# Stacked first-layer state, the second layer's first products in the first layer's tail, D times x from the copy, and the gate product on another engine

## What was changed

In the first layer the state of 8 heads, before 64 rows by 512 columns, becomes 128 rows by 256 columns, heads 4 to 7 under heads 0 to 3. Its products are cut in two halves, a second copy of C is made for the lower rows by one more Silu, and the decays of the state are copied into the stacked form. In the same layer the low half of the MLP's input (`h2T_low`) moves from behind the fourth convolution to behind the third. The last two passes of the first layer take in the second layer's projections, convolutions, Silus and first row forms of step 0. D times x is computed from the copy of x in SBUF and not from PSUM, and the bank's next user waits for the copy alone. The second layer's gate product goes from GpSimd to VectorE, behind the update of the state.

```diff
+        CC = sb("Ct", [P, T])
+        Ct, C2 = CC[0:64, :], CC[64:P, :]
+        exs = sb("exs", [P, CH * 4])
...
-        S, S1 = SS[0:64, :], SS[:, 0:2 * P]
+        S1 = SS[:, 0:2 * P]
...
+            s0.zs.wait_ge(sp, STEPS - 1, CH)
+            nT_stored.wait_ge(sp, 0, 16)
+            load_hT(0)
+            xn_sig.wait_ge(sp, STEPS - 1, CH)
+            x1_stored.wait_ge(sp, 0, 16)
+            load_x1(0)
...
-            def gated1(i, c):
-
-                q = c % 2
-                s1.y0.wait_ge(pool, i, c + 1)
-                s1.zs.wait_ge(pool, i, c + 1)
-                g.tensor_tensor(yb[:, q, :], yb[:, q, :], zs[:, q, :], ALU.mult).then_inc(s1.yg.sem, 1)
...
-                gated1(*divmod(n, CH))
...
+            def second_c(L, s, i):
+                n, cp = L.state, L.cpart
+                s.t1.wait_ge(act, i, 0)
+                a.activation(C2[0:n, :], s.u_buf[cp:cp + n, 4, :], ACT.Silu).then_inc(s.c2.sem, 1)
...
+            def raw1(i, j):
+                blk, n = (j - 1) % 5, 5 * i + j
+                p = bank[(2 if i else 0) + n % 2]
+                act.wait_ge(s1.head_full[n % 2], n // 2 + 1)
+                if n == 0:
+                    s0.g_full.wait_ge(act, STEPS - 1, CH)
+                    s0.c2.wait_ge(act, STEPS - 1, 1)
+                    s0.halo.wait_ge(act, STEPS - 1, 5)
+                if j == 0:
+
+                    front1(act, "xt", CH * (i - 1) - 1)
+                    front1(act, "inter", CH * (i - 1) - 1)
+                    s1.g_full.wait_ge(act, i - 2, CH)
...
+
+            def silu1(i, j):
+                blk = (j - 1) % 5
+                ub, cb = UB[i % 2], CB[i % 2]
+                s1.u.wait_ge(act, i, j + 1)
+                if i == 0 and j == 0:
+                    s0.t1.wait_ge(act, STEPS - 1, CH)
...
+
+            def chunk1(i, c):
+                q, n = c % 2, CH * i + c
+                p = front1(act, "z", n)
+                if n == 0:
+                    for last in (s0.yg, s0.xs, s0.xdt, s0.xd, s0.y0):
+                        last.wait_ge(act, STEPS - 1, CH)
+                s1.yg.wait_ge(act, i, c - 1)
+                a.activation(zs[:, q, :], p[:, :], ACT.Silu).then_inc(s1.zs.sem, 1)
+                p = front1(act, "xt", n)
+                s1.xs.wait_ge(act, i, c - 1)
+                s1.y0.wait_ge(act, i, c - 1)
+                a.activation(Xsb[:, q, :], p[:, :], ACT.Copy).then_inc(s1.xsb.sem, 1)
+                s1.xsb.wait_ge(act, i, c + 1)
+                for k in range(NH1):
+                    ins = a.activation(XD[:, q, P * k:P * (k + 1)], Xsb[:, q, P * k:P * (k + 1)], ACT.Copy,
+                                       scale=W[1]["D"][:, k:k + 1])
+                ins.then_inc(s1.xd.sem, 1)
...
+                if f is None:
+                    raw1(0, 2)
+                    raw1(0, 3)
...
                 if b is not None:
                     h2T_copies()
+                if f is None:
+                    raw1(0, 4)
...
+                    second_c(L, s, f)
                     chunk(L, s, f, 0)
                 for c in range(CH):
                     if b is not None:
                         for j in LATE_UPS[c]:
                             up(b, j)
+                    if f is None:
+                        silu1(0, c)
+                        if c + 1 == CH:
+                            silu1(0, 4)
...
+                elif f is not None:
+                    raw1(0, 0)
+                else:
+                    chunk1(0, 0)
...
+                elif f is not None:
+                    raw1(0, 1)
...
-                a.activation(Xsb[:, q, :], p[:, :], ACT.Copy).then_inc(s1.xsb.sem, 1)
-                for k in range(NH1):
-                    ins = a.activation(XD[:, q, P * k:P * (k + 1)], p[:, P * k:P * (k + 1)], ACT.Copy,
-                                       scale=W[1]["D"][:, k:k + 1])
-                ins.then_inc(s1.xd.sem, 1)
...
+                for half in range(2):
+                    rows = slice(64 * half, 64 * (half + 1))
+                    ch.put(v.tensor_copy(exs[rows, :].rearrange("p (c h) -> p c h", c=CH),
+                                         s.ex_buf[rows, 2, 0:n].rearrange("p (c h) -> p c h", c=CH)
+                                         [:, :, 4 * half:4 * half + 4]))
+                ch.see(dve)
                 s.S.wait_ge(dve, i, 0)
-                v.tensor_scalar(S[:, :], S[:, :], flags[0:64, bass.ds(i, 1)], None,
-                                ALU.mult).then_inc(s.S.sem, 1)
+                v.tensor_scalar(S1, S1, flags[:, bass.ds(i, 1)], None, ALU.mult).then_inc(s.S.sem, 1)
...
-                s3 = S[:, :].rearrange("p (h e) -> p h e", h=nh)
-                ch.put(v.tensor_tensor(s3, s3, ex3[0:n, 2, :].unsqueeze(2).to_broadcast([n, nh, hp]), ALU.mult))
+                s3 = S1.rearrange("p (h e) -> p h e", h=nh // 2)
+                ch.put(v.tensor_tensor(s3, s3, exs[:, 4 * c:4 * c + 4].unsqueeze(2).to_broadcast([P, nh // 2, hp]),
+                                       ALU.mult))
...
-                v.tensor_tensor(S[:, :], S[:, :], p[0:n, :], ALU.add).then_inc(s.S.sem, 1)
+                v.tensor_tensor(S1, S1, p[:, 0:2 * P], ALU.add).then_inc(s.S.sem, 1)
...
+            def conv1(i, j):
+                blk, ub, w = (j - 1) % 5, UB[i % 2], W[1]["conv"]
+                s1.xb.wait_ge(dve, i, 2 * (j + 1))
+                for k in range(3):
+                    ins = v.scalar_tensor_tensor(out=ub[:, blk, :], in0=xbuf[:, blk, k:k + T],
+                                                 scalar=w[:, blk, k:k + 1], in1=ub[:, blk, :], op0=ALU.mult,
+                                                 op1=ALU.add)
+                    if k < 2:
+                        op(ins)
+                    else:
+                        ins.then_inc(s1.u.sem, 1)
...
-                    for j in range(4):
+                    for j in range(3):
                         conv(L, s, f, j, dve0)
                         keep_halo(L, s, f, j)
                 if b is not None:
                     h2T_low()
+                if f is None:
+                    for j in range(5):
+                        conv1(0, j)
                 if f is not None:
-                    conv(L, s, f, 4, dve0)
-                    keep_halo(L, s, f, 4)
+                    for j in range(3, 5):
+                        conv(L, s, f, j, dve0)
+                        keep_halo(L, s, f, j)
                 if f is not None:
-                    start(L, s, f)
+                    start(L, s, f, dve0)
...
+                def gated1():
+                    s1.zs.wait_ge(dve, i, c + 1)
+                    s1.y0.wait_ge(dve, i, c + 1)
+                    v.tensor_tensor(yb[:, q, :], yb[:, q, :], zs[:, q, :], ALU.mult).then_inc(s1.yg.sem, 1)
+
                 if n + 1 == CH * STEPS:
+                    gated1()
                     return
                 p = front1(dve, "state", n)
                 s1.S.wait_ge(dve, i, c)
                 if (n + 1) % (CH * STEPS // NB) == 0:
                     v.memset(S1, 0.0).then_inc(s1.S.sem, 1)
+                    gated1()
                     return
                 for k in range(NH1 // 2):
                     sl = slice(P * k, P * (k + 1))
...
                                                  scalar=EXS[:, 2 * n + k:2 * n + k + 1],
                                                  in1=p[:, sl], op0=ALU.mult, op1=ALU.add)
                 ins.then_inc(s1.S.sem, 1)
+                gated1()
...
-            conv1(0, 0)
...
-            for j in range(1, 5):
-                conv1(0, j)
...
-                filled(mm(p[:, :], s.Ct_buf[:, cols(c)], S[:, :]), s, L, f"inter{c}")
-                p = open_front(pe, L, s, i, f"state{c}")
+                mm(p[:, 0:2 * P], s.Ct_buf[:, cols(c)], S1[0:64, :]).then_inc(s.half.sem, 1)
+                r = open_front(pe, L, s, i, f"state{c}")
                 s.bs.wait_ge(pe, i, c + 1)
                 s.xs.wait_ge(pe, i, c + 1)
-                filled(mm(p[0:64, :], Bs[:, q, :], Xs[:, q, :]), s, L, f"state{c}")
+                mm(r[0:64, 0:2 * P], Bs[:, q, :], Xs[:, q, 0:2 * P])
+                filled(mm(r[64:P, 0:2 * P], Bs[:, q, :], Xs[:, q, 2 * P:4 * P]), s, L, f"state{c}")
+                s.half.wait_ge(pe, i, c + 1)
+                s.c2.wait_ge(pe, i, 1)
+                filled(mm(p[:, 2 * P:4 * P], C2[:, cols(c)], S1[64:P, :]), s, L, f"inter{c}")
...
+            def in_proj1(i, j):
+                n, w = 5 * i + j, W[1]
+                p = bank[(2 if i else 0) + n % 2]
+                if n == 0:
+                    s0.t1.wait_ge(pe, STEPS - 1, CH)
+                elif n == 1:
+                    s0.S.wait_ge(pe, STEPS - 1, CH + 1)
+                if j == 0:
+                    s1.hT_loaded[i % 2].wait_ge(pe, i, 16 - 8 * (i % 2))
+                if n == 35:
+                    pe.wait_ge(pre_read, 1)
+                if n >= 2:
+                    s1.xb.wait_ge(pe, 0, 2 * (n - 1))
```

(149 more changed lines are left out.)

8 lines of the change are left out of this document (removed).

## The program it belongs to

```python
xn = _layernorm(x)
x = x + L0_attn(xn) + L0_ffn(xn)     # mixer (8 heads, state 16, 3 taps) and MLP; a tree of 256 leaves
xn = _layernorm(x)
x = x + L1_attn(xn) + L1_ffn(xn)     # mixer (4 heads, state 64, 4 taps); 8 experts, top 1024 tokens each

def mixer(u):                        # of both layers
    z, xBC, dt = split(u @ W_in)
    x, B, C = split(silu(causal_conv(xBC)))
    dt = softplus(dt + dt_bias)
    # per head: state = state * exp(dt * A) + dt * x (outer) B;  y = state @ C + D * x
    yg = y * silu(z)
    return (yg * rsqrt(mean(yg * yg) + 1e-5) * norm_w) @ W_out
```

## Where the time went without the edit

| what | value |
|---|---|
| median time of 3 runs | 1532.46 us |
| time of the profiled execution | 1534.23 us |
| its span in the profile | 1532.4 us |
| PE (TensorE) busy | 1438.8 us, 94% |
| DVE (VectorE) busy | 1045.9 us, 68% |
| ACT (ScalarE) busy | 761.9 us, 50% |
| POOL (GpSimd) busy | 535.7 us, 35% |
| 450 to 535 us (first layer, in its loop): PE / DVE busy of 85 us, granted TensorE clock | 83.06 / 62.77 us, 1.00 |
| 664 to 700 us (first layer's tail): of 36 us | 28.32 / 13.13 us, 0.81 |
| 700 to 742 us (first layer's last pass): of 42 us | 35.83 / 7.43 us, 0.87 |
| 742 to 760 us (start of the second layer): of 18 us | 13.97 / 16.73 us, 0.74 |
| 760 to 780 us: of 20 us | 13.44 / 14.95 us, 0.83 |
| 865 to 950 us (second layer, 8 chunks): of 85 us | 79.76 / 73.17 us, 0.96 |

### Its profile

How to read it: one execution, slowest core, us unless ns; L and a number is a source line. 1 busy time by engine, 2 the same in 40 slices (tenths; PEclk the granted TensorE clock), 3 DMA queues, 4 the chain that set the end, 5 groups by cost and what they waited for, 6 DMA issues and landing times.

```text
span 1532.4 us, 22928 instructions
## 1 busy us (share of the span) xinstructions
PE 1438.8 (94%) x7443; PEld 1063.4 (69%) x7443; DVE 1045.9 (68%) x2390; ACT 761.9 (50%) x1600; POOL 535.7 (35%) x631
## 2 busy tenths in 40 slices
PE   6899999999999999998698999999899999999996
PEld 4566767676766767677355555555578888888895
DVE  6978686867769686842687887878756465555542
ACT  4262533426262533522376676777656555555552
POOL 1344243342524234341123233332425343544343
PEclk9999999999999999998799998999999999999998
DMA  6120201203030201100411212211025333533322
GB/s 216 62 70 15 97 28 57 68 4 120 0 110 14 97 27 44 67 20 23 170 30 66 68 39 70 66 47 61 32 91 111 71 67 87 111 74 74 83 50 28
DMA packets 71847, 100.92 MB, mean 66 GB/s; under 512 B 13000, under 2 KB 58192, under 8 KB 71760
## 3 DMA queue, kind: packets, MB, share of 16 engines
q1 hardware_dynamic: 59472, 82.77, 16.6%
q0 software_dynamic: 12288, 17.05, 6.6%
HBM read 74.30 MB, written 25.49 MB: 65 GB/s over the span
## 4 chain that ended last, share of the span: by engine, by line
PE 63%; issue 16%; DVE 10%; POOL 8%; ACT 1%; DMA 1%; SPq 0%; DVEq 0%; POOLq 0%; ACTq 0%
PE bank L2160 59%; DVE u L1529 3%; POOL yb L960 2%; POOL Xs L952 2%; POOL ry L968 1%; PE bank L2269 1%; PE bank L2538 1%; DVE am L1973 1%; PE bank L2237 1%; POOL out L1018 1%; PE bank L2366 1%; POOL xg L991 1%; DVE xo L1690 1%; PE bank L2295 0%; DVE h2Tl L1697 0%
## 5 line engine op out<-in xcount | busy, mean ns | idle before, releaser
L2119 DVE TENSOR_TENSOR aml<-m0big,amh 128x512 fp32r<-128x512 f32 x128 | 88.0, 688 | 176.0 <-ACT amh L1385 175.9
L1018 POOL DMA_INDIRECT out<-EW,IDX x64 | 103.6, 1619 | 221.3 <-DVE EW L2114 206.7
L1380 ACT ACTIVATE m0big<-bank,eb 128x512 f32<-128x512 f32 x128 | 87.9, 687 | 162.8 <-PE bank L2160 147.2
L2160 PE MATMUL bank<-w2h,amh 128*128 128x256 f32 x512 | 147.9, 289 | 0.0
L2160 PE MATMUL bank<-w2h,aml 128*128 128x256 f32 x512 | 144.7, 283 | 0.0
L2160 PE MATMUL bank<-w2l,amh 128*128 128x256 f32 x512 | 144.6, 283 | 0.0
L1135 ACT ACTIVATE am<-bank,b 128x512 f32<-128x512 f32 x64 | 44.0, 687 | 151.8 <-PE bank L2160 151.2
L2160 PE MATMUL bank<-EW,am 128*128 128x256 f32 x512 | 115.8, 379 | 0.0
L2160 PEld LDWEIGHTS bank<-EW,am 128*128 128x128 f32 x512 | 97.2, 190 | 13.5 <-ACT am L1135 0.3
L2160 PEld LDWEIGHTS bank<-w2h,amh 128*128 128x128 f32 x512 | 97.6, 191 | 8.3 <-issue 5.8
L2160 PE MATMUL bank<-xTh,w1h 128*128 128x512 f32 x256 | 102.1, 399 | 0.6 <-DVE xTl L2036 0.6
(11 more groups left out here) (347 smaller groups left out, 3729.6 us busy)
## 6 DMA issues: line engine op xcount, KB each, us to landing
EW<-in_e_w SPq DMA_DIRECT2D x16, 1024.0 KB, 5.5
dA0b<-dA_d SPq DMA_DIRECT2D x16, 512.0 KB, 3.7
E<-dA_d SPq DMA_DIRECT2D x16, 512.0 KB, 5.5
m0big<-dA_d SPq DMA_DIRECT2D x16, 512.0 KB, 4.7
xin<-in_L_attn_x SPq DMA_DIRECT2D x8, 512.0 KB
xp<-in_L_attn_x SPq DMA_DIRECT2D x8, 512.0 KB, 3.8
rows_d<-xo SPq DMA_DIRECT2D x8, 512.0 KB, 3.0
x_d<-xb SPq DMA_DIRECT2D x8, 512.0 KB, 4.1
```

The costliest lines, as they stand in the source:

```text
L1018: g.indirect_dma_start(out=out_rows, out_offset=bass.IndirectOffsetOnAxis(ap=IDX[:, 4 * u + c:4 * u + c + 1], axis=0), in_=ye[:, q, c, :], ...
L1380: a.activation(am2[:, j % 2, :], bank[j % 2][:, :], ACT.Gelu, bias=eb1[:, u // 2, j:j + 1]).then_inc(gelu_sig.sem, 1)
L2119: v.tensor_tensor(aml[:, j % 4, :], am2[:, j % 2, :], amh[:, j % 4, :], ALU.subtract).then_inc(am_low.sem, 1)
L2160: return t.matmul(out_, lhsT, rhs, start=first, stop=last)
```

## Timing with the edit

The kernel now needs 2.3% less time.

The changed kernel takes a median of 1498.32 us in 4 runs (1497.14 to 1499.52), the kernel before 1532.83 us in 4 runs of the same job (1532.32 to 1535.23). The ratio is 0.9772, with a 95% interval of 0.9755 to 0.9789. That is 34.5 us less, inside the forecast range, and one and a half times the 22 us that the sum gave. The profiled execution took 1497.89 us, its span is 1496.1 us.

The account below looks back on a forecast made before the run. TensorE was taken to bound the first layer, VectorE the border, with the second layer's chain shared by TensorE, ScalarE, VectorE and GpSimd. About 9 + 6 + 6 + 3 - 2 = 22 us gave 1510 us, range 1496 to 1525.

Parts of the forecast that it names:

- The moved first products: Border between the layers: 9 us gained as convolutions leave VectorE's queue, about 3 us paid in the tail, 6 us net.
- The stacked state: First-layer recurrence products: 2.1 us becomes about 1.8 us, 0.3 us a chunk, 8 to 10 us over 32 chunks.
- The earlier low half of the MLP's input: First-layer loop: one convolution less ahead returns most of TensorE's 10.4 us of waits, about 6 us.
- The second layer: Bank handed on before D times x gains 3 us (at most 5.2); gate on VectorE's busy queue loses 2 us.
- The slower side: VectorE bounds the second layer, 0.7 us per gate, halves' waits eat first-layer gain: about 1538 us; chance of slower 0.05.

## Afterwards

### Why the prediction was right in its direction and too small

The forecast was 1510 us from a sum of 22 us; the change took 34.5 us (ratio 0.9772, 0.9755 to 0.9789). The same program in a later job had a ratio of 0.9801 (0.9745 to 0.9857), so some us of the 34.5 depend on the execution. The main cause is the move of the second layer's first products under the first layer's last passes: putting them alone back costs 13.2 us in the stretches concerned, where the forecast counted 6 us. By the two profiles, which lie 36.3 us apart, 15.8 us went in the first layer up to its last pass but one, 14.9 us in the last two passes and the border to the second layer, 4.1 us in the second layer, 1.4 us behind it.

- **The moved first products.** The largest part, and the step that failed. The prediction counted 9 us at the border and took off 3 us that the first layer's tail would pay. The border fell from 35.8 to 25.3 us, close to that; but the tail paid nothing. Its last pass took 2.9 us less with the fifth projection and the first rows in it, and the pass before it took up four projections at no cost (83.4 us with them, 83.5 us without). The cause is TensorE's clock: in the last pass before the change it had idle gaps and ran at 0.82 of full speed on average, 0.50 in stretches, which is the lower of its two levels, 1.2 GHz; with the products in the gaps it ran at 0.97. With the products put back behind the barrier and all else as changed, the last pass was at 48.7 us and 0.82 again and the border at 35.4 us, 13.2 us more in all. With nothing but unused matmuls of the same shapes added to the tail of the kernel before, the last pass fell from 48.6 to 45.3 us, and the kernel got faster with more work (ratio 0.9979, 0.9967 to 0.9991). How much of it an execution keeps goes with its clock: in five profiles with the moved products the last pass took 45.7, 45.7, 46.2, 46.3 and 48.5 us at clocks of 0.97, 0.96, 0.95, 0.94 and 0.92. The profile before showed the low clock of these stretches; the prediction counted idle time there and left the clock out. It also called TensorE largely waiting at the border, where the profile before had it busy for 25.4 of 35.8 us, at a clock of 0.78.
- **The stacked state.** Predicted 8 to 10 us, as 0.3 us of TensorE time in each chunk. The prediction's own terms, 0.70 and 1.28 us, add up to 1.98 us and not to its 1.8 us. In the traces the recurrence's products take 1.83 us and not 2.05 us, from the first start to the next kind of product, 0.22 us a chunk, and with the state alone back in its old form a steady pass takes 84.88 us and not 84.00 us. In the loop the mechanism was right and the size a little high: 7.0 us over its six passes, 2.6 us of them in the first. Ahead of the first MLP input the kernel with the old state was another 4.5 us behind; how much of that belongs to the state and how much to the clock is not settled. Of five profiles with the stacked state four reach that point at 88.0 to 88.8 us, and one, at a clock of 0.86, at 94.2 us; three with the old state reach it at 91.8 to 93.1 us, at clocks of 0.91 to 0.95. So the state may have a part in the 3.6 us by which the changed kernel's profile is ahead of the one before there, but no run separates it from the clock.
- **The earlier low half of the MLP's input.** Predicted 6 us, out of 10.4 us that TensorE had waited for it. With it put back behind the fourth convolution a steady pass takes 85.38 us, 1.38 us more, 7.2 us have gathered between the first MLP input and the last pass, and the waits of TensorE's products for it are 8.5 us, where the changed kernel's trace lists none. Right mechanism, priced a little low.
- **The second layer.** Predicted 3 us from handing the bank on before D times x and 2 us lost to the gate on VectorE. The loss is the second step that failed. At full clock, two stretches of four chunks with both parts took 41.75 and 43.66 us where the kernel before took 43.33 and 46.35 us; with the gate alone back on GpSimd they took 41.75 and 46.37 us. So the bank gives 1.6 us in the one stretch and the gate 2.7 us in the other, and the gate on VectorE ends the last chunk 1.3 us sooner. The waits for D times x (5.2 us) and for GpSimd's scaled rows (8.0 us) are both gone, but those for the state grew from 7.9 to 14.0 us. How much of the gain a run keeps depends on the clock: over the whole layer the same code took 334.0 to 346.4 us in five profiles, the kernel before 338.1 us. So the 4.1 us of the first profile are in part luck.
- **The slower side**, VectorE as the bound of the second layer with 0.7 us for each gate, did not come: no stretch that was at full clock before and after was longer. Two of the five profiles have a layer longer than the 338.1 us before, 338.8 and 346.4 us, at mean clocks of 0.94 and 0.92 against 0.97.

### What to carry to other kernels

Before pricing work that is moved into idle gaps of TensorE, read the granted clock of the stretch that takes it up: here, at 0.82 on average, the moved products were free and made their neighbours faster. Undo one part at a time and read its price in the stretch where it acts, since the total also holds what the clock did elsewhere: here one kernel lost 12 us in a layer that had not been touched. Where a wait was seen in the profile (10.4 us for one operand), swapping two steps of a queue on the engine that makes the operand can give most of it back (here 7.2 us).

### What the runs showed of the hardware

Adding matmuls that nobody reads made a kernel faster, by 0.2%: its last pass of the first layer went from 48.6 us at a mean clock of 0.82 to 45.3 us at 0.97. In the second layer the clock fell to 0.50 behind waits in which TensorE does nothing, in some executions and not in others: behind the same wait of 2.30 us it stayed at 1.00 in one profile of the changed kernel and fell in another, and four runs of that program took 1499.88 to 1516.98 us with mean clocks from 0.974 to 0.960. And such waits grew with the change: TensorE's waits for the state were 7.9 us in 6 before (2.7 us the longest) and 14.0 us in 6 after (3.5 us the longest). With the gate back on GpSimd they were 17.0 us in 10 (3.6 us the longest), and with the first products back behind the barrier 13.9 us, so neither of these moves is the cause; what is left of the change in this layer is the bank that is handed on before D times x, which no run undid alone. The mean clock of the layer was 0.97 before and 0.92 to 0.95 in five profiles with the changed second layer; the kernel before with the unused matmuls in its tail had 0.96. That the longer waits make the falls more frequent is not shown.
